# Gathering rows through a token table instead of scattering them, in a cross-attention and mixture-of-experts kernel

### Which function is being tuned?

```python
# x [8,112,256], ctx [8,375,256], 8 heads of 64, 8 experts, top 2, F = 1024, all float32
ln  = layer_norm(layernorm(x));  xn = layer_norm(ctx)
q   = ln @ Wq;  k_x, v_x = xn @ Wkv;  k_l, v_l = ln @ Wkv
k   = concat(rope(k_x), k_l);  v = concat(v_x, v_l)          # 375 + 112 keys
x   = x + tanh(g_xattn) * (softmax(q k^T * 64**-0.5) v) @ Wo
t   = layernorm(x)
P   = softmax(t @ Wg);  top 2 of 8, renormalized -> P_norm
y_e = gelu(t @ W1[e] + b1[e]) @ W2[e] + b2[e]
x   = x + tanh(g_ffn) * sum_e P_norm[e] * y_e
```

### What was edited?

Each token's normalized row is now stored once, in token order, with its eight routing weights behind it. Only 256 blank rows are filled. For each choice VectorE or GpSimd forms two one-hot vectors, one of the slot's place in a block of 128 and one of its block, the second multiplied with the token's number; matmuls that sum over tokens turn them into a table of 128 x 66 token numbers in PSUM. Empty places get the number of a blank row. GpSimd gathers each half tile by this table in an indirect DMA, and the same table gives the places of the adds; for the overflow tiles columns of the table are read back from DRAM. A tile is gathered behind the adds of the tile three before it. Scatters, the copies of the rows for the second choice, and the fill of the 8,448 rows are gone.

The product with b2 is formed per pair of batches, with 16 rows of weights instead of 64. Two of its four parts come behind the first tile's transposes. The weights of expert 3 and later are issued as soon as their buffer is free, with no tile loads between them. In attention the third key tile is taken out and rotated at step 17 instead of 18, ahead of the normalization of the batch before in GpSimd's order. Near the start GpSimd waits for four latent normalizations before its first large subtraction.

```diff
+    def split(self, dve, n):
+
+        c = GROUPS[n]
+        dve.wait_ge(self.slots_done, n + 1)
+        dve.tensor_scalar(self.low[:, :, c], self.slots[:, :, c], P - 1, None, ALU.bitwise_and) \
+            .then_inc(self.split_done, 1)
+        dve.tensor_scalar(self.block[:, :, c], self.slots[:, :, c], 7, BLOCKS - 1, ALU.logical_shift_right,
+                          ALU.bitwise_and).then_inc(self.split_done, 1)
+
+    def blocks(self, dve, n):
+
+        c = GROUPS[n]
+        count = c.stop - c.start
+        dve.wait_ge(self.split_done, 2 * n + 2)
+        columns = self.column[:].rearrange("q (a b j) -> q a b j", a=1, b=1).broadcast_to([M, 2, count, BLOCKS])
+        block = self.block[:, :, c].rearrange("q k (b a) -> q k b a", a=1).broadcast_to([M, 2, count, BLOCKS])
+        dve.tensor_tensor(self.named[:, :, c], columns, block, ALU.is_equal).then_inc(self.block_done, 1)
+
+    def lanes(self, dve, n, ks, c):
+
+        count, k, first = c.stop - c.start, ks.stop - ks.start, GROUPS[n].start
+        dve.wait_ge(self.split_done, 2 * n + 2)
+        lanes = self.lane[:].rearrange("q (a b p) -> q a b p", a=1, b=1).broadcast_to([M, k, count, P])
+        low = self.low[:, ks, c].rearrange("q k (b a) -> q k b a", a=1).broadcast_to([M, k, count, P])
+        dve.tensor_tensor(self.lane_hot[n][:, ks, c.start - first:c.stop - first], lanes, low, ALU.is_equal) \
+            .then_inc(self.lanes_done, 1)
+
+    def lines(self, eng, step, n):
+
+        c = GROUPS[n]
+        count = c.stop - c.start
+        eng.wait_ge(self.block_done, n + 1)
+        names = self.name[:, c].rearrange("q (k b a) -> q k b a", k=1, a=1).broadcast_to([M, 2, count, BLOCKS])
+        step(eng, eng.tensor_tensor(self.named[:, :, c], self.named[:, :, c], names, ALU.mult))
+        for k in range(2):
+            eng.tensor_tensor(self.line_hot[n][:, k].rearrange("q b (e j) -> q b e j", e=E),
+                              self.sel[:, k, c].rearrange("q b (e j) -> q b e j", j=1).broadcast_to([M, count, E, BLOCKS]),
+                              self.named[:, k, c].rearrange("q b (e j) -> q b e j", e=1).broadcast_to([M, count, E, BLOCKS]),
+                              ALU.mult).then_inc(self.lines_done, 1)
+
+    def finish(self, dve, sums):
+
+        dve.wait_ge(self.listed, 1)
+        self.step(dve, dve.scalar_tensor_tensor(self.empty[:, 0:E * BLOCKS], sums, 0.0, self.pad[:, 0:E * BLOCKS],
+                                                ALU.is_equal, ALU.mult))
+        dve.scalar_tensor_tensor(self.where[:, 0:E * BLOCKS], sums, -1.0, self.empty[:, 0:E * BLOCKS], ALU.add, ALU.add) \
+            .then_inc(self.where_done, 1)
...
                 sp.dma_start(to1[:], w1[e].rearrange("(k p) f -> p k f", p=P)).then_inc(w1_loaded[e], 16)
@@ -475,8 +531,24 @@
             sp.wait_ge(ktr_done.sem, ktr_done.at(B // 2 - 1, 1, JT))
             beside["load_biases"](sp)
...
+            def store_rows(c):
+                sp.dma_start(rows_dram[c.start * M:c.stop * M, 0:D].rearrange("(b m) d -> m b d", m=M), x2[:, c]) \
+                    .then_inc(router.stored, 16)
+
+            def store_weights(c):
+                sp.dma_start(rows_dram[c.start * M:c.stop * M, D:ROW].rearrange("(b m) e -> m b e", m=M),
+                             router.pnorm[:, c]).then_inc(router.stored, 16)
+
+            before, last = (B // 2 - 1, 0), (B // 2 - 1, 1)
+            sp.wait_ge(x2_done.sem, x2_done.at(*before, 0))
+            store_rows(GROUPS[0])
+            sp.wait_ge(x2_done.sem, x2_done.at(*last, 0))
+            store_rows(GROUPS[NEXT])
+            sp.wait_ge(router.pnorm_done, 1)
+            store_weights(GROUPS[0])
+
...
                     if not first:
                         rotate(pool, t, p, 1)
-                if s == 18:
+                if s == 17:
                     if not first:
                         rotate(pool, t, p, 2)
 
...
@@ -597,17 +655,12 @@
                 beside["set_tables"](pool)
                 output_rstd(*before)
                 keep_x1(*before)
-                pool.wait_ge(filled, 32)
-                pool.wait_ge(row_copied.sem, row_copied.at(*last, -1))
                 pool.wait_ge(router.tables_set, TABLES)
-                pool.wait_ge(router.gated, 2)
-                pool.wait_ge(router.slots_done, 1)
-                scatter_rows(GROUPS[0].start, GROUPS[0].stop)
+                router.lines(pool, router.pool_steps, 0)
+                pool.wait_ge(router.share_done, 1)
+                router.spread(pool, router.pool_steps, GROUPS[0])
+                router.lines(pool, router.pool_steps, NEXT)
                 output_rstd(*last)
...
                 if s == 16:
                     keep_key(t, p, 0)
-                if s == 18:
+                if s == 17:
                     raw_key(t, p, 2)
...
                 act.copy(wide[0][:, 1], w1s[:, 1]).then_inc(w1h_done, 1)
                 keep_turned(4)
                 act.wait_ge(orstd_done.sem, orstd_done.at(*last, 1))
                 weights_of(LAST, scale=orstd[:])
-                copy_rows(B - 1, last)
+                act.wait_ge(x2_done.sem, x2_done.at(*last, 1))
+                act.dma_start(rows_dram[(B - 1) * M:TOK, 0:D], x2[:, B - 1]).then_inc(router.stored, 16)
+                late = slice(GROUPS[NEXT].start, B)
+                act.wait_ge(router.pnorm_done, 2)
+                act.dma_start(rows_dram[late.start * M:TOK, D:ROW].rearrange("(b m) e -> m b e", m=M),
+                              router.pnorm[:, late]).then_inc(router.stored, 16)
                 act.wait_ge(w2_loaded[0], 16)
...
                 place(NEXT - 1)
                 output(*before, 2)
+                router.split(dve, 0)
+                router.blocks(dve, 0)
+                router.lanes(dve, 0, slice(0, 1), GROUPS[0])
+                router.lanes(dve, 0, slice(1, 2), slice(0, 3))
                 dve.wait_ge(logit_done, 7)
                 router.find(dve, logits_of, GROUPS[NEXT])
                 router.mark(dve, NEXT)
                 router.carry(dve, NEXT)
-                router.weigh(dve, rows1, rows2, gates, NEXT)
+                router.lanes(dve, 0, slice(1, 2), slice(3, 6))
                 place(NEXT)
+                router.split(dve, NEXT)
+                router.blocks(dve, NEXT)
+                router.lanes(dve, NEXT, slice(0, 2), GROUPS[NEXT])
                 last_output(*last, 0)
                 last_output(*last, 1)
                 dve.wait_ge(logit_done, 8)
                 router.find(dve, logits_of, GROUPS[LAST])
                 router.mark(dve, LAST)
                 last_output(*last, 2)
-                router.weigh(dve, rows1, rows2, gates, LAST)
+                router.weigh(dve, gates, slice(GROUPS[NEXT].start, B), LAST + 1)
+                router.spread(dve, router.step, slice(GROUPS[NEXT].start, B))
                 place(LAST)
-                router.spread(dve)
-                beside["bias_rows"](dve, low_first)
+                router.split(dve, LAST)
+                router.blocks(dve, LAST)
+                router.lanes(dve, LAST, slice(0, 2), GROUPS[LAST])
+                router.lines(dve, router.step, LAST)
...
                 values(*last, 3)
                 place(NEXT)
                 project_output(*last)
+                pe.wait_ge(router.lanes_done, 1)
+                pe.wait_ge(router.lines_done, 1)
+                list_rows(0, 0, range(0, 3))
                 pe.wait_ge(x1_done.sem, x1_done.at(*last, 1))
                 turn(4, x_all, (B - 1,))
+                list_rows(0, 0, range(3, 5))
                 pe.wait_ge(tokf_done, 5)
                 pe.wait_ge(router.found, 7)
                 logits(B - 1, wg_c)
+                list_rows(0, 0, range(5, 6))
+                pe.wait_ge(router.lanes_done, 2)
+                pe.wait_ge(router.lines_done, 2)
+                list_rows(0, 1, range(0, 2))
                 place(LAST)
+                list_rows(0, 1, range(2, 3))
+                pe.wait_ge(router.lanes_done, 4)
+                list_rows(0, 1, range(3, 6))
+                pe.wait_ge(router.lines_done, 4)
+                list_rows(NEXT, 0, range(1))
+                list_rows(NEXT, 1, range(1))
+                pe.wait_ge(router.lanes_done, 5)
+                pe.wait_ge(router.lines_done, 6)
+                list_rows(LAST, 0, range(1))
+                list_rows(LAST, 1, range(1))
                 count_all()
+
+            def list_rows(n, k, batches):
+
+                for i in batches:
+                    last = pe.matmul(list_sums, router.lane_hot[n][:, k, i], router.line_hot[n][:, k, i],
+                                     start=(n, k, i) == (0, 0, 0), stop=(n, k) == (LAST, 1))
+                if (n, k) == (LAST, 1):
+                    last.then_inc(router.listed, 1)
...
-                at = sp.value_load(plan[0:1, 1, i - E:i - E + 1], min_val=0, max_val=XROWS - T)
-                load_rows(i, bass.ds(at, T))
-
             sp.wait_ge(*over_at["projected"])
```

(109 more changed lines are left out.)

184 lines of the change are left out of this document (91 added, 93 removed).

### What did one profiled run look like?

The page is one execution under the profiler, slowest core; times in us unless marked ns, Lnnn a source line. Parts: engine busy times, 40 slices in busy tenths (PEclk is TensorE's granted clock), DMA queues, the critical chain, the costliest instruction groups (busy, mean ns, idle before and its releaser), DMA issues.

```text
span 473.8 us, 8940 instructions
## 1 busy us (share of the span) xinstructions
PE 422.2 (89%) x3041; PEld 355.1 (75%) x3041; DVE 319.6 (67%) x749; ACT 268.3 (57%) x569; POOL 207.3 (44%) x209
## 2 busy tenths in 40 slices
PE   1799978999999999999989628989999999999993
PEld 1788746776767676767767513989999999999993
DVE  4654848576765758485557346798888888887861
ACT  2541166857585766668565330666666666666640
POOL 3342038555556675665720651024444444433443
PEclk9999999999999999999989865899999999999998
DMA  7300010001000099900910273947776877664323
GB/s 236 102 2 32 0 34 2 32 3 31 3 14 22 0 286 225 236 23 1 327 37 2 63 251 95 322 114 221 223 225 206 229 206 205 201 193 134 46 30 38
DMA packets 41831, 55.10 MB, mean 116 GB/s; under 512 B 1730, under 2 KB 37138, under 8 KB 41793
## 3 DMA queue, kind: packets, MB, share of 16 engines
q1 hardware_dynamic: 36816, 48.88, 34.0%
q0 software_dynamic: 4960, 5.72, 7.4%
q10 hardware_dynamic: 16, 0.00, 0.0%
HBM read 39.45 MB, written 15.16 MB: 115 GB/s over the span
## 4 chain that ended last, share of the span: by engine, by line
PE 58%; POOL 12%; DVE 11%; issue 7%; DMA 5%; ACT 3%; another core or an unknown queue 2%; POOLq 1%; ACTq 0%; DVEq 0%; SPq 0%
PE sc L1250 4%; PE ph L1780 4%; PE ph L1781 4%; PE ph L1782 4%; PE py L1818 4%; PE py L1819 4%; PE py L1820 4%; PE pt L1258 4%; DMA out<-yv,xt 4%; PE po L1275 3%; POOL krow L440 3%; POOL krot L430 3%; POOL krot L434 3%; PE pk L1104 3%; PE pk L1105 2%
## 5 line engine op out<-in xcount | busy, mean ns | idle before, releaser
L1587 POOL DMA_INDIRECT out<-yv,xt x28 | 63.3, 2260 | 119.6 <-DVE yv L1719 115.3
L1607 ACT ACTIVATE hf<-ph,b1t 128x256 f32<-128x256 f32 x112 | 47.1, 472 | 51.7 <-PE ph L1782 51.0
L955 DVE TENSOR_REDUCE negmax<-sc 112x1 f32<-112x487 f32 x64 | 39.5, 659 | 47.3 <-PE sc L1250 47.3
L719 ACT ACTIVATE prob<-sc,negmax 112x487 f32<-112x487 f32 x64 | 42.2, 664 | 25.1 <-DVE negmax L955 24.8
L727 ACT COPY probt<-pt 125x448 f32<-125x448 f32 x64 | 34.1, 536 | 37.4 <-PE pt L1258 37.4
L1258 PEld LDWEIGHTS pt<-ident,prob 112*125 112x125 f32 x256 | 35.5, 191 | 8.3 <-DVE prob L965 4.4
L1699 DVE CAST hh<-hf 128x512 fp32r<-128x512 f32 x56 | 24.1, 431 | 24.3 <-ACT hf L1607 23.5
L1275 PEld LDWEIGHTS po<-probt,vals 125*64 125x64 f32 (+1 forms) x512 | 24.8, 137 | 20.5 <-issue 16.5
L1258 PE MATMUL pt<-ident,prob 112*125 112x112 f32 x256 | 39.2, 277 | 1.1 <-DVE prob L965 1.1
L1701 DVE TENSOR_TENSOR hl<-hf,hh 128x512 fp32r<-128x512 f32 x56 | 38.8, 693 | 1.9
L1250 PE MATMUL sc<-keys,queries 64*112 64x488 f32 x128 | 35.3, 629 | 0.9 <-ACT keys L687 0.9
(11 more groups left out here) (303 smaller groups left out, 1287.1 us busy)
## 6 DMA issues: line engine op xcount, KB each, us to landing
w_first<-in_L_ffn_W SPq DMA_DIRECT2D x10, 1024.0 KB
w_next<-in_L_ffn_W SPq DMA_DIRECT2D x10, 1024.0 KB, 6.9
rows_scratch<-blank SPq DMA_DIRECT2D x2, 4257.0 KB, 32.3
w_third<-in_L_ffn_W SPq DMA_DIRECT2D x8, 1024.0 KB
xt<-rows_scratch SPq DMA_DIRECT2D x14, 258.0 KB, 2.8
ctx_t<-in_ctx SPq DMA_DIRECT2D x8, 375.0 KB
w_first<-in_L_xattn_Wkv SPq DMA_DIRECT2D x1, 1024.0 KB, 8.6
x_all<-in_x SPq DMA_DIRECT2D x2, 448.0 KB, 4.2
```

Of the source, the lines that this page charges most:

```text
L719: act.activation(prob[:, prob_at(h), 0:JA], sc[h % 2][0:M, 0:JA], ACT.Exp, bias=negmax[:, h % 2:h % 2 + 1], accum_out=total[:, p, h:h + 1] ...
L1587: pool.indirect_dma_start(out=out, out_offset=bass.IndirectOffsetOnAxis(ap=xt[i % 3][:, n, D + 1:D + 2].bitcast(I32), axis=0), in_=yv[:, i ...
L1607: last = act.activation(hf[:, n % 3, u], ph[n % 3][:, u * T:(u + 1) * T], ACT.Gelu, bias=b1t[:, col])
```

### How fast was the old version?

| | before |
|---|---|
| median of 3 runs | 477.16 us (474.33 to 483.99) |
| profiled execution | 475.57 us, span 473.8 us |
| busy | TensorE 89%, VectorE 67%, ScalarE 57%, GpSimd 44% |
| TensorE in 60 to 236 us, middle of attention | 166.53 of 176 us, clock 1.00 |
| TensorE in 265 to 300 us, seam | 20.39 of 35 us, clock 0.61 |
| TensorE and VectorE in 300 to 310 us, first expert tile | 10.00 and 9.73 of 10 us |
| TensorE in 360 to 460 us, experts | 98.74 of 100 us |
| an indirect add of an expert's result, GpSimd | 2,260 ns, 28 of them |
| HBM read, written | 39.45 MB, 15.16 MB |

### Did it help?

Run time went up by 1.8%.

The changed kernel took 486.32 us in the median (481.42 to 489.52, 10 runs), beside 478.35 us (474.25 to 484.46, 10 runs) for the kernel before. The ratio is 1.0185, 95% interval 1.0135 to 1.0235: slower by 8 to 9 us where 8.5 us less were forecast. The profiled execution took 487.5 us, span 485.8 us.

What follows compares the result with a forecast made beforehand. Taking the middle of attention as bound by TensorE (166.5 of 176 us busy) and TensorE as 98.7% busy in the expert stage, it summed 6 + 1.5 + 1 = 8.5 us off 475.6 to 477.2: 468 us, range 461 to 476.

Steps and rivals of the forecast that it cites:

- 6 us from the earlier rotation of the third key tile: Middle of attention: rotating half a head sooner, ahead of normalization on GpSimd, takes back most of TensorE's 6.0 + 1.5 us waits.
- 1.5 us from the seam: Between routing and experts: table and gathers replace scatters, transposes begin near 291 us, half the bias product moves behind; net 1.5 us.
- a stop of 4.47 us: Seam between routing and experts: stop without a releaser in the trace, expected to stay since the third expert's weights still load.
- GpSimd has room in the expert stage, and a gather costs 1.25 us: Expert stage: two adds of 2.26 us and two gathers of about 1.25 us fit a tile of some 12 us.
- the strongest way to the other side: Expert stage: gathers queue behind GpSimd's adds, 1.3 us late in each of 11 later tiles; 14 us lost against 8: 483 us.
- 1 us from earlier weights: Expert stage: TensorE is already 98.7% busy, so issuing weights earlier gives at most 1 us.

### Why was the prediction wrong?

The main cause: in the expert stage the rows of a tile were gathered behind two adds on GpSimd and came late. This cost 13.9 us in the traces; with the gathers issued ahead of the adds the kernel took 474.5 us, 15 us less than the changed kernel. The second cause has nothing to do with it: a rotation on GpSimd that was moved half a head forward fell on small statistics of VectorE, 7.4 us in the trace; with the rotation at its old place the kernel took 480.4 us, 7.6 us less. The change had made the stretch from the seventh output projection to the first expert tile about 11 us shorter, and some 2 us or more of that came back inside the first tile. The ratio to the kernel before was 1.0185 as changed, 0.9869 and 1.0027 with one of the two put right, and 0.9745 with both.

**6 us from the earlier rotation of the third key tile: wrong in sign.** The forecast saw TensorE's 7.5 us of waits for the rotation in the middle of attention and took them back. They did vanish. But it counted as an advantage that the rotation would now stand ahead of the normalization of the batch before in GpSimd's order, and did not look at what VectorE does in those microseconds: the statistics of that normalization, single numbers per row with two tensors as inputs. Three of them took 0.88, 1.25 and 1.21 us instead of 0.15, each ending with one of GpSimd's passes of 1.28 us. The next row maximum came 3 us late, TensorE ran dry some microseconds later, and its clock fell to 0.50. A batch took 27.6 us instead of 25.7, or 26.5 us where the clock held: about 0.8 us for the delay itself, net of the wait that was saved, and 1.1 us for the clock. The same three passes had stretched VectorE's work before too, 3.30 us instead of 1.05 for the normalization of the context, but TensorE did not wait for that; moving the rotation moved the collision onto work that has no slack. With GpSimd's rotation alone moved back, and ScalarE's part left early, a batch took 25.7 to 25.8 us again.

The Trainium skill, in "GPSIMD Engine Reference", section "Specifications", says that GpSimd's SBUF interfaces are shared with VectorE, in contention with VectorE's instructions that have two SBUF inputs or run in a two-port mode. The rows agree: the instructions that stretched, two TENSOR_TENSOR and a SCALAR_TENSOR_TENSOR, have two such inputs. The three TENSOR_SCALAR of the context, with one tensor as input, stretched as well, to 3.30 us; whether they run in a two-port mode no run here shows.

**1.5 us from the seam: right in sign, far too small.** The eighth projection to the first expert transpose fell from 24.0 to 15.9 us, and the stretch before it from 16.5 to 13.8. The new chain itself was added up well: 2.8 us from the last slots to the finished table, which took 3.05, and 7.4 us from the slots to the first transpose, which took 8.6. Two things stood in it that the sum left out: the first gather went out 2.3 us after the table, behind the store of the last routing weights (5.02 us from issue to landing), and its landing had been estimated at 2 us, where the first six took 2.7 in the median. Against the 9.5 us of the kernel before 8.6 is a gain of 0.9 us, and it is no gain on the whole: with half of the product with b2 moved behind these transposes, the first tile took 10.6 us instead of 8.7, and 13.3 us in the kernel with the gathers first, where the clock stayed at 0.50 until 302 us. What was missed is the rest, between the eighth projection and the last slots: 14.5 us before, 7.3 us in the changed kernel. The forecast expected a stop of 4.47 us, for which the trace had no releaser, to stay, and put it down to the weights that load then. Without 12 of its 16 scatters the kernel before lost this stop and another of 3.3 us ahead of it, the 14.5 us became 7.3, and its seam fell from 24.0 to 16.8 us; with the weights moved away instead, the seam stayed at 24.7 us, with a stop of 5.2 us in it. Each is a single execution, but the stops are told from rows and not from the total. So the scatters caused the stops, and being rid of them is nearly all that the table brought there. A stop that no row explains was booked as a constant, when it stood between instructions that the change removes.

**GpSimd has room in the expert stage, and a gather costs 1.25 us: this step failed.** It compared GpSimd's sum of work with the 12 us of a tile. What decides is the time from a tile's result, which frees the buffer, to the arrival of the next rows in it: 0.8 us to the first add, 5.4 us for both adds with their gap, 3.3 us for the issue of two gathers, and about 4 us more until the second landed, 13.5 us in all. TensorE comes for them 11.9 us after the result. From tile 3 to tile 11 each odd tile was late for it: TensorE waited 7.0 us in all, and its clock was 0.91 from 380 to 420 us, which is an estimated 3.6 us more (9% of 40 us). The forecast named late gathers as the strongest way to the other side, with the right mechanism and the right size (14 us lost; measured 13.9), though not in the right tiles: five late ones with a lower clock behind them, not eleven by 1.3 us each. It gave a total slower by over 2% a chance of 0.06. With the gathers issued first, TensorE was busy 99.65 of 100 us, and from the second tile's transposes to the last's it took 140.8 us instead of 154.7. Whether their place ahead of the adds in GpSimd's program or in its DMA queue did it stays open.

**1 us from earlier weights: not refuted.** The whole expert stage shows no gain once the gathers are on time, 154.2 us against 153.7 before, but the first tile lost 4.6 us of it. From the second tile on it took 140.8 us against 145.0: most tiles at 11.6 to 11.7 us instead of 11.8, and none of the two waits for tile loads, 1.3 us in sum, that the kernel before had behind 400 us. How much of these 4.2 us the earlier weights gave, and how much the tile loads that are gone, no run isolates.

**What stays open.** Why scatters stop TensorE, VectorE and ScalarE for microseconds is not shown. Nor is the tail explained, 2 us longer in every trace of a kernel with the change (29.1 to 29.2 us); VectorE now reads the expert's number ahead of each last scaling, but no run isolates it. The first projection starts 1.7 us later in the changed kernel, after a fall of the clock between 62 and 70 us; in a kernel whose attention was that of before (the one without 12 scatters) it started 2.3 us later too, so this is not laid to the change.

### What carries over to other kernels?

Before moving work on GpSimd, look at which VectorE instructions run in its new place, and in the old one: small ones with two inputs waited out whole GpSimd passes here, and what counted was whether they stood on the chain that feeds TensorE. For a ring of buffers that one engine both empties and refills, put the refill ahead of the emptying when the buffer allows it, and check the path from release to arrival against one tile's time, not the engine's share. When a change wins in one stage and loses in others, cut both traces at common markers first; the total said 1.9% slower, and held a gain of 2.5% behind two losses. Put one marker behind the place to which work was moved: the first expert tile hid part of the seam's cost here.

### What did the runs show of the hardware?

- A VectorE instruction with two inputs and one element per row took 0.15 us alone and 0.88 to 1.25 us when it met a two-input GpSimd pass; it ended with that pass. Three operations on 125x256 with one tensor as input took 3.30 us together beside such passes, and 1.05 us alone.
- GpSimd's own issues varied too. Its issue of an indirect add took 2.35 and 2.44 us right behind a tile's result, and 1.62 and 1.59 us when it went out some 2 us later, behind the gathers; the gathers took 1.49 to 1.52 us in the one place and 1.02 to 1.19 us in the other. The Trainium skill, in "DMA: Bandwidth & Descriptors", section "SWDGE vs HWDGE vs iDMA", says that GpSimd writes descriptor rings into SBUF state from which VectorE locks it out in a two-port mode. That may bear on these durations, but VectorE ran the same kinds of instructions in both places, and no run here isolates it.
- In the changed kernel TensorE was idle for 1.2 and 0.6 us of two stretches of 2 us and was granted 0.50 in the next, with work to do. In one batch of the kernel with the gathers first it was idle as long (136 to 140 us) and the clock stayed at 1.00, so no rule is drawn. Single waits of 1.0 to 1.5 us, about one in a batch, left the clock of the kernel before at 1.00.
- Twelve indirect scatters of 112 rows each, issued 1.25 us apart, went with stops of 3.3 and 4.5 us for which the trace shows no releaser; without them there were none.
